# State products of a selective scan summed on TensorE as transposes, tokens x channels, and the sum turned back

### What does this kernel compute?

```python
x = x + linear_attention(layernorm(x))          # 16 heads, squared scores
x = x + ffn(layernorm(x))                       # int8 weights, 768 hidden
x = x + scan_layer(layernorm(x))                # below
x = x + fp4_ffn(x)                              # input, weights and hidden quantised in blocks of 16

def _mamba(x, Win, convw, convb, Wx, Wdt, bdt, Alog, Dp, Wout):
    u, z = split(x @ Win.T)
    u = silu(causal_conv(u, convw) + convb)
    dtr, Bm, Cm = split(u @ Wx.T)
    dt = softplus(dtr @ Wdt.T + bdt)
    A = -exp(Alog)
    def step(h, ins):
        h = exp(dt_t[..., None] * A) * h + (dt_t * u_t)[..., None] * B_t[:, None, :]
        y_t = einsum('bdn,bn->bd', h, C_t)       # the sum over the 16 states
        return h, y_t
    y = scan(step) + u * Dp
    return (y * silu(z)) @ Wout.T
```

### What does the change do?

The sum over states is now built transposed. For each product, four 128x128 blocks are loaded as weights and the identity is streamed past them in transpose mode, accumulating in PSUM as tokens x channels. The product with D is done in the same layout: u's blocks as weights, the diagonal streamed. When a block's 16 states are summed, ACT copies the bank to a new buffer `yT`, PE turns it back with four transposes into an `SB` bank, and DVE's `gate` reads that bank. The bank of y is now freed by ACT's copy. `d_gate0` and `d_gate1` get places on PE and ACT and later ones on DVE; `d_out` of direction 1 and two `p_dt` copies move, and the other side work stays where it was.

```diff
+        yT = sb("yT", [P, 2, T])
...
-        row("d_gate1", 1, -1, DVE=[3, 3.1])
+        row("d_gate1", 1, -1, PE=[6.5, 7.5], ACT=[4.9, 5.9], DVE=[8.5, 9.5])
...
-        row("d_out", 1, -1, PE=[6.1, 6.2, 7, 8], DVE=[7, 9])
+        row("d_out", 1, -1, PE=[10.1, 10.2, 11, 11.5], DVE=[12, 13])
...
-        row("p_dt", 1, 0, PE=[37, 37.1, 45, 52], ACT=[40, 41, 46, 53])
+        row("p_dt", 1, 0, PE=[37, 37.1, 45, 52], ACT=[38.1, 39.1, 46, 53])
...
-        row("d_gate0", 0, 0, DVE=[40, 40.1])
+        row("d_gate0", 0, 0, PE=[39.5, 40.5], ACT=[37.5, 38.5], DVE=[41, 42])
...
-        row("d_gate1", 0, 0, DVE=[69.1, 71])
+        row("d_gate1", 0, 0, PE=[71, 72], ACT=[69.5, 70.5], DVE=[73, 74])
...
-        row("d_gate0", 1, 0, DVE=[101.5, 102])
+        row("d_gate0", 1, 0, PE=[103, 104.5], ACT=[101.5, 102.5], DVE=[106.2, 107.3])
...
+            "d_gate0": (1, lambda r, n: [(m_yg, NM * r + n + 1)]), "d_gate1": (1, lambda r, n: [(m_yg, NM * r + 2 + n + 1)]),
...
+            def sums(b, r, m):
+                act.wait_ge(*m_acc.by(b, HALF * r + HALF // 2 * (m // 2 + 1) - 1 + m % 2))
+                act.wait_ge(*m_yt.by(b, NM * r + m - 1))
+                act.copy(yT[:, m % 2, :], YB[m % 2]).then_inc(m_ye.sem, 1)
...
             def gate(b, r, m):
-                dve.wait_ge(*m_acc.by(b, HALF * r + HALF // 2 * (m // 2 + 1) - 1 + m % 2))
+                dve.wait_ge(*m_yt.by(b, NM * r + m + 1))
                 dve.wait_ge(*m_zs.by(b, r + 1))
-                src = YB[m % 2]
+                src = bank(f"d_gate{m // 2}", r, m % 2)
...
+            def turn_back(b, r, m):
+                pe.wait_ge(*m_ye.by(b, NM * r + m + 1))
+                take_bank(pe, b, f"d_gate{m // 2}", r, m % 2)
+                for i in range(NT):
+                    ins = pe.transpose(bank(f"d_gate{m // 2}", r, m % 2)[:, i * P:(i + 1) * P], yT[:, m % 2, i * P:(i + 1) * P], ident[:, :])
+                ins.then_inc(m_yt.sem, 1)
...
-                    pe.wait_ge(*m_yg.by(b, NM * r + m - 1))
-                    pe.matmul(y, diagD[:, r, m, :], u[r][:, m, :], start=True, stop=False)
+                    pe.wait_ge(*m_ye.by(b, NM * r + m - 1))
+                    for i in range(NT):
+                        pe.matmul(y[:, i * P:(i + 1) * P], u[r][:, m, i * P:(i + 1) * P], diagD[:, r, m, :], start=(i == 0), stop=False)
                 pe.wait_ge(*multiplied(b, j))
-                pe.matmul(y, ident[:, :], hb[s % HBS][:, m % 2, :], start=False, stop=(n == NS - 1)).then_inc(m_acc.sem, 1)
+                for i in range(NT):
+                    ins = pe.matmul(y[:, i * P:(i + 1) * P], hb[s % HBS][:, m % 2, i * P:(i + 1) * P], ident[:, :], start=False,
+                                    stop=(n == NS - 1 and i == NT - 1), is_transpose=True)
+                ins.then_inc(m_acc.sem, 1)
```

More of the change, by code:

```diff
@@ L263, in block_kernel @@
         m_z_ps, m_zc, m_zs = signal("m_z_ps", 2 * NM), signal("m_zc", 2 * NM), signal("m_zs", 2)
-        m_yg = signal("m_yg", 2 * NM)
+        m_ye, m_yt, m_yg = signal("m_ye", 2 * NM), signal("m_yt", 2 * NM), signal("m_yg", 2 * NM)
         m_op, m_res = signal("m_op", 2 * NT), signal("m_res", 4)
@@ L1015, in _ @@
                     "p_in": project, "p_silu": convolved, "p_x": low_rank, "p_dt": step_size, "p_sp": softplus,
-                    "z_in": gate, "z_silu": gate_silu}
+                    "z_in": gate, "z_silu": gate_silu, "d_gate0": sums, "d_gate1": lambda b, r, k: sums(b, r, 2 + k)}
             def decay(b, j):
@@ L1548, in _ @@
                     "m_turn": mamba_turn, "q_turn": fp4_turn, "q_gate": fp4_gate, "q_up": fp4_up, "q_hturn": fp4_hturn, "q_down": fp4_down,
-                    "p_in": project_u, "z_in": project_z, "p_x": low_rank, "p_dt": step_sizes, "d_out": project_out}
+                    "p_in": project_u, "z_in": project_z, "p_x": low_rank, "p_dt": step_sizes, "d_out": project_out,
+                    "d_gate0": turn_back, "d_gate1": lambda b, r, k: turn_back(b, r, 2 + k)}
             def add_state(b, j):
```

### What does the profiler show before the change?

One profiled execution on the slowest core, in us unless ns is written; L12 is line 12 of the kernel. 1 busy time (PEld: TensorE's weight loads), 2 busy tenths in 40 slices (PEclk: granted clock), 3 DMA queues, 4 the chain that ended last, 5 costly groups with the idle time before them and its releaser, 6 DMA issues.

```text
span 5631.2 us, 57340 instructions
## 1 busy us (share of the span) xinstructions
PE 4908.6 (87%) x16876; PEld 2480.4 (44%) x16908; DVE 4424.1 (79%) x6148; ACT 3296.2 (59%) x5391; POOL 4068.2 (72%) x1994
## 2 busy tenths in 40 slices
PE   6788889898889988889888898988899888898886
PEld 3343444444435444344444444444354444444434
DVE  5578877877888787887878778777887878778885
ACT  4556656555666555656556665556665566555553
POOL 1577867777777777877777677777777778777894
PEclk8899999999999999999999999999999999999898
DMA  4334433434333343443333434343333434333341
GB/s 138 98 124 141 135 123 124 141 118 133 125 130 125 123 140 113 135 130 124 131 121 123 128 123 138 121 139 119 129 131 120 141 115 137 124 124 131 128 150 51
DMA packets 374279, 710.26 MB, mean 126 GB/s; under 512 B 45446, under 2 KB 82886, under 8 KB 371622
## 3 DMA queue, kind: packets, MB, share of 16 engines
q1 hardware_dynamic: 373974, 706.60, 38.9%
HBM read 688.55 MB, written 17.89 MB: 125 GB/s over the span
## 4 chain that ended last, share of the span: by engine, by line
PE 59%; POOL 12%; issue 12%; DVE 10%; ACT 6%; DMA 0%; POOLq 0%; DVEq 0%; SPq 0%; ACTq 0%
PE psum L1562 22%; PE psum L1397 6%; POOL arena_m L808 5%; PE psum L1438 5%; PE psum L1518 4%; PE psum L1542 4%; PE psum L1409 3%; PE psum L1455 3%; POOL arena_m L815 3%; DVE psum L1286 2%; PE psum L1510 2%; DVE arena_m L1294 2%; PE psum L1473 2%; PE psum L1351 2%; ACT psum L1030 2%
## 5 line engine op out<-in xcount | busy, mean ns | idle before, releaser
L808 POOL TENSOR_TENSOR arena_m<-arena_m 128x1024 f32<-128x1024 f32 x1024 | 2438.4, 2395 | 269.0 <-DMA arena_m<-brow 135.8
L1562 PE MATMUL psum<-arena_m,ident 128*128 128x512 f32 x4096 | 2046.6, 620 | 24.2 <-POOL arena_m L815 21.6
L1286 DVE TENSOR_TENSOR_SCAN psum<-psum,arena_m 128x512 f32<-128x512 f32 x1280 | 1543.3, 1218 | 268.0 <-ACT psum L1030 255.5
L1030 ACT ACTIVATE psum<-arena_m,Aneg 128x512 f32<-128x512 f32 x2048 | 1377.7, 689 | 521.0 <-DVE arena_m L1294 489.6
L815 POOL TENSOR_TENSOR arena_m<-arena_m 128x1024 f32<-128x1024 f32 x384 | 910.3, 2371 | 375.2 <-DVE arena_m L1286 374.8
L1562 PEld LDWEIGHTS psum<-arena_m,ident 128*128 128x128 f32 x4096 | 770.6, 198 | 858.6 <-issue 746.7
L1286 DVE TENSOR_TENSOR_SCAN arena_m<-psum,arena_m 128x512 f32<-128x512 f32 x768 | 932.8, 1215 | 144.5 <-ACT psum L1030 140.6
L1294 DVE TENSOR_TENSOR arena_m<-psum,arena_m 128x512 f32<-128x512 f32 x1280 | 857.2, 670 | 0.1
L909 ACT ACTIVATE arena_a<-psum 128x512 f32<-128x512 f32 (+3 forms) x1024 | 389.3, 437 | 285.0 <-PE psum L1397 281.6
L1397 PE MATMUL psum<-arena_a 64*128 64x512 f32 (+3 forms) x2048 | 383.8, 471 | 90.8 <-ACT arena_a L909 90.6
L1473 PE MATMUL psum<-wB,arena_a 128*128 128x352 f32 x1024 | 360.6, 483 | 112.0 <-DVE arena_m L1253 48.8
(11 more groups left out here) (139 smaller groups left out, 5896.3 us busy)
## 6 DMA issues: line engine op xcount, KB each, us to landing
arena_m<-brow SPq DMA_DIRECT2D x2048, 256.0 KB, 3.7
wB<-kept_B SPq DMA_DIRECT2D x16, 1408.0 KB, 6.2
wU<-kept_U SPq DMA_DIRECT2D x32, 512.0 KB, 4.8
wU<-kept_Z SPq DMA_DIRECT2D x32, 512.0 KB, 4.9
wO<-kept_O SPq DMA_DIRECT2D x32, 512.0 KB, 5.1
wA<-kept_A SPq DMA_DIRECT2D x16, 768.0 KB, 6.6
wB<-kept_B SPq DMA_DIRECT2D x16, 768.0 KB, 4.4
wA<-kept_A SPq DMA_DIRECT2D x16, 640.0 KB, 6.3
```

The costliest lines, as they stand in the source:

```text
L808: pool.tensor_tensor(hb[s % HBS], bS[s % RBS].unsqueeze(1).to_broadcast([P, 2, T]), du[:, two, :], ALU.mult).then_inc(m_dbu.sem, 1)
L1030: act.activation(EB[j % EBS], dt[r][:, m, :], ACT.Exp, scale=Aneg[:, r, m, n:n + 1]).then_inc(m_dA.sem, 1)
L1286: dve.tensor_tensor_scan(v if by_pool(s) else EB[j % EBS], EB[j % EBS], v, 0.0, ALU.mult, ALU.add).then_inc(m_scan.sem, 1)
L1562: pe.matmul(y, ident[:, :], hb[s % HBS][:, m % 2, :], start=False, stop=(n == NS - 1)).then_inc(m_acc.sem, 1)
```

### How fast was the old version?

| what | value |
|---|---|
| measured, median of 3 | 5625.56 us (5624.08 to 5636.8) |
| profiled execution | 5632.94 us, span 5631.2 us |
| busy share PE, DVE, POOL, ACT | 87%, 79%, 72%, 59% |
| busy us PE, DVE, POOL, ACT | 4908.6, 4424.1, 4068.2, 3296.2 |
| TensorE weight loads (overlap PE) | 2480.4 us, 16908 of them |
| mean granted TensorE clock | 0.946 |
| chain that ended last, by engine | PE 59%, POOL 12%, issue 12%, DVE 10%, ACT 6% |

### What was expected?

PE was taken as the fullest engine (87% busy, 59% of the chain). 530 us off the path less some 110 us of new PE work gave 420 us, of which about 300 us would remain: 5320 us, between 5080 and 5620 us.

### What happened to the run time?

Slower: a run takes 1.8% more time than it did.

The kernel became slower: 5732.46 us (5731.58 to 5734.76) against 5628.73 us, a ratio of 1.0183 with a 95% interval of 1.0166 to 1.0201. That is 104 us more, where 300 us less were forecast; the time lies above the stated range of 5080 to 5620 us. The profiled execution has a span of 5729.6 us at a mean granted clock of 0.901 (before 0.946).

What follows compares the result with a forecast made beforehand.

Steps and rivals of the forecast that it cites:

- 300 us less: Whole kernel: of 420 us off the path, about 300 us taken as left, since DVE, POOL and issue hold some back.
- save PE some 760 us: Sums over the states on PE: 0.86 us per two-pass sum becomes 0.49 us, 0.37 us off, 2048 times.
- VectorE and the other engines would keep part of that from showing: DVE has 4424 us of work, 85% busy at 5200 us; POOL, DVE and issue already hold a third of the chain.
- the forecast of 5320 us: Time of the whole changed kernel, between 5080 and 5620 us; chance of faster by over 0.3% put at 0.77.
- 110 us of new work: On the path: new PE work, some 110 us, taken off the 530 us gained there, leaving 420 us.
- 63 + 50 us on PE and 75 us on ScalarE: Added work: 128 turns back 63 us, product with D in short pieces 50 us, 128 ScalarE copies 75 us.
- 650 were forecast: PE's busy time: net 650 us less, after the added turns back and product with D.
- the sentence that ScalarE has room: ScalarE, busy 59%, takes 128 copies, 75 us; the copy at place 4.9 asks for sums that should be long done.
- The rival named was the clock: Granted clock falls from 0.946 to 0.75: PE work 4250 becomes 5360 us, kernel about 5800 us; any slowdown over 0.3%: 0.17.

### Why was the prediction wrong?

The main cause: the transposed sums alone took 351 us off (the kernel before with only them changed ran in 5282.5 us), and what came with them put 450 us back, more than the whole gain. It has two terms. The output projection of the backward direction, moved on PE from slots 6-8 to 10-11.5, costs 151 us: the sums with that one row moved ran in 5433.5 us. The rest is 299 us (5433.5 to 5732.5 us), the largest term: handing each finished sum over through a copy and a turn back, with the later gate and two moved copies of another piece (`p_dt`). Nearly all of it lies in the slots at and behind the hand-overs: slots 7-8, 40-42, 71-74 and 104-106 are 18.7 us longer in each element of the batch, of 19.2 us in all (read from the starts of VectorE's scans, one per slot). At least 100 us of it is the copy's standing on ScalarE: with the copies on VectorE, at the places where the gate had been, the kernel took 5632.7 us, although VectorE had 68 us more to do.

Point by point:

- That four short transposes in place of two long passes would save PE some 760 us was right: four transposes start 0.43 to 0.49 us before their successor, where two passes of 512 columns took 0.86. That PE's busy time fell by 762 us with the sums alone (4908.6 to 4146.3) is in part luck: the sums' own busy time fell by 873 us, the product with D rose by 14 (143.4 to 157.2), and the rest of PE's work by 97, at a granted clock of 0.919 in place of 0.946.
- That VectorE and the other engines would keep part of that from showing was right, too: 351 of 762 us came through. That the forecast of 5320 us is within 1% of this half of the change is luck, as it was made for the whole and had 110 us of new work taken off the gain.
- The new work was the term that was mis-sized: it was put at 63 + 50 us on PE and 75 us on ScalarE, with 110 us of it on the path, and what came with the sums costs 450 us. The work itself was about as large as forecast: the turning transposes are busy for 80.0 us, the product with D for 35 us more than before, and ScalarE for 62 us more; PE's busy time fell by 580 us in all, where 650 were forecast. The step that failed is the sentence that ScalarE has room, and that its copy at place 4.9 (before its slot 5) asks for sums that should be long done. They are: in the changed kernel ScalarE waited 8.6 us for them. But the question was the other way round, who waits for the copy. The changed kernel's trace, for the copy's line:

```profile
  PE psum L1579: 8.6, 2
who waited for it (us, times):
  PEld psum L1576: 163.9, 63
  PE psum L1576: 143.3, 62
```

- Before, VectorE's gate freed the sum's bank at its slot 3, and PE waited 6.9 us in all; with the transposed sums alone it waited 59.5 us. Now ScalarE frees the bank at places 4.9 and 5.9, behind decays that wait for VectorE and squares of scores that wait for PE, and PE waits 143.3 us. The timeline of the changed kernel, PE and then ScalarE:

```profile
2253.58 2.08 PE L1576 MATMUL psum<-diagD,arena_m 128*128 128x128 f32 x8 [4.86 <-ACT yT L1002]
...
2256.44 1.64 PE L1404 MATMUL psum<-arena_a 64*128 64x384 f32 x4
2258.01 0.66 PE L1547 MATMUL psum<-ident,yT 128*128 128x128 f32 x4
2259.52 1.16 PE L1576 MATMUL psum<-diagD,arena_m 128*128 128x128 f32 x8 [0.85 <-ACT yT L1002]
...
2248.90 0.69 ACT L1037 ACTIVATE psum<-arena_m,Aneg 128x512 f32<-128x512 f32 x1 [1.03 <-DVE arena_m L1301]
2250.61 0.69 ACT L1037 ACTIVATE psum<-arena_m,Aneg 128x512 f32<-128x512 f32 x1 [1.02 <-DVE arena_m L1301]
2251.24 1.06 ACT L911 ACTIVATE arena_a<-psum 128x512 f32<-128x512 f32 x2
2252.32 0.69 ACT L1037 ACTIVATE psum<-arena_m,Aneg 128x512 f32<-128x512 f32 x1
2252.95 0.58 ACT L1002 COPY yT<-psum 128x512 f32<-128x512 f32 x1
2253.42 0.69 ACT L1037 ACTIVATE psum<-arena_m,Aneg 128x512 f32<-128x512 f32 x1
2258.11 0.87 ACT L911 ACTIVATE arena_a<-psum 128x384 f32<-128x384 f32 x2 [4.00 <-PE psum L1404]
2258.87 0.59 ACT L1002 COPY yT<-psum 128x512 f32<-128x512 f32 x1
```

- PE stands 4.86 us for the first copy (the last additions had ended at 2248.7); its scores come after that, ScalarE stands 4.00 us for the scores; the second copy is behind them, and PE stands again. An engine that is 59% busy has room on average and none in this place. The Trainium skill, TensorE: Matmul & The Clock Gate, "Architectural detail", says that ScalarE and VectorE take their queues strictly first in, first out; the trace agrees, as the copy of a sum long done sat behind scores that were not.
- The moved projection was in the diff and the prediction never priced it: the term was put at nothing, and it costs 151 us. With the transposed sums and this row alone it puts 10 us of PE work in front of two scores for which ScalarE waited 13.51 us (9.86 us in the changed kernel), and the second of its two banks is freed by an addition that VectorE reaches only after those scores. With it moved out of there the changed kernel's slots 11 to 13 fell from 24.4 to 11.2 us per element, but it cost 7.3 us in slots 25 to 30, and the kernel was only 47 us faster.
- The rival named was the clock: at a mean of 0.75 the time would be 5800 us. Two windows, of the changed kernel over slots 0 to 16 of one element and of the kernel before over slots 0 to 15 (length, PE, PEld, DVE, ACT, POOL, clock, DMA):

```profile
2242.70:2300.00 57.30, 39.75 (x204) 26.41 (x203) 33.88 (x42) 20.31 (x40) 29.01 (x17) 0.82 0.30 97
```

```profile
2213.00:2252.00 39.00, 36.07 (x116) 17.58 (x114) 31.47 (x38) 19.08 (x37) 25.73 (x15) 0.99 0.43 134
```

- In the first PE is busy for 39.75 of 57.30 us, in the second for 36.07 of 39.00: it is the waits that grew. The clock did fall, from 0.946 to 0.901, but it doesn't order the times. With the transposed sums alone it was 0.919 and the kernel 6.2% faster; with the copies on VectorE it was 0.906, hardly above the changed kernel's, and the kernel 100 us faster; with the old sums and the rest of the change it was 0.942 and the kernel 7% slower. It makes the waits dearer: in the run with the transposed sums and the projection's row, sixteen passes of the projection took 6.56 us at a granted clock of 0.55 and the next sixteen 3.62 us at 1.00. The same 8192 transposes were busy for 1174.0 us with the sums alone (clock 0.919) and for 1203.7 us in the changed kernel, 2.5% more; over all of PE's work that would be some 100 us, an estimate from these two rows, and no run shows how much of it reached the time. The Trainium skill, TensorE: Matmul & The Clock Gate, "Part 4: PE-mode transpose", says that transposes don't count as PE activity the same way. By that rule the clock should sink when 4096 of the 16876 matmul passes become transposes, and it sank by 0.027, from 0.946 to 0.919; no run here tells this from PE's busy share, which fell from 87% to 78% with it.

What stays open: of the 299 us for the hand-over, 100 us are shown to be the copy's standing on ScalarE (and up to 168 if VectorE's 68 us of new work lie wholly on the path). PE's wait for the copy is only a part of that: with ScalarE's copies about a slot earlier this wait fell from 143.3 to 65.2 us and the kernel by 42 us, to 5690.3. The remaining 199 us are PE's 512 turning transposes, the gate's later place (VectorE waits 76.2 us there for the turned sums, and still 70.8 us with the copies on VectorE), the added jobs for the shared banks and the two moved `p_dt` copies; no run divides them. The changed kernel without its turn back can't, since with the gate reading ScalarE's copy in SBUF the gate took 1544 ns in place of 684, and the kernel 5785.0 us.

### What carries over to other kernels?

Price a change of such a pipeline by the handings over that it moves, not by the busy time that it moves: for each new instruction ask who waits for it and what stands ahead of it in its engine's order, above all when it frees a buffer. An engine with 40% idle time is no free place for it if its list at that point waits for the engine to be served. And when a change brings places along, run the arithmetic and the places apart: here one half took 351 us off and the other put 450 us back.

### What was not expected of the hardware?

In the changed kernel without its turn back the gate read two operands from SBUF (128x512 float32) in place of one from SBUF and one from PSUM, and its time was not constant: 664 ns at least, 1695 in the median, 2762 at most. The lines of that run's trace, for the gate and then for its timeline on VectorE and on GpSimd:

```profile
L1266 DVE TENSOR_TENSOR arena_m<-yT,arena_m x128: 664/1695/2762, 295.7 to 5690.1; 128x512 f32<-128x512 f32 x128
```

```profile
371.53 2.56 DVE L1266 TENSOR_TENSOR arena_m<-yT,arena_m 128x512 f32<-128x512 f32 x1
375.15 0.67 DVE L1266 TENSOR_TENSOR arena_m<-yT,arena_m 128x512 f32<-128x512 f32 x1
...
371.16 2.38 POOL L809 TENSOR_TENSOR arena_m<-arena_m 128x1024 f32<-128x1024 f32 x1
```

The first gate starts while GpSimd is in a product that ends at 373.54 us, and ends at 374.09; the second meets no GpSimd product and takes 0.67 us. Over all 128: the 94 that started during a GpSimd product ended 0.548 us after its end, with a spread of 2 ns, and the other 34 took 0.66 to 0.69 us. So the gate waits for the whole of the other instruction. The Trainium skill, SBUF — State Buffer, "Who interferes with whom", says that a VectorE instruction with two SBUF inputs contends with a GpSimd instruction that reads SBUF, over a shared pair of ports that is an exclusive lock; this run agrees, with 860 ns more per gate. In the kernel before and in the changed kernel, with one of the gate's inputs in PSUM, it took 661 to 693 ns throughout.
